# Embedding with contraction outermost over six PSUM banks, half of the first unit's convolutions on VectorE, stores by chunk, one table for Exp and Ln, and a new static order

### Which function is being tuned?

```python
h = silu(patches @ W1 + b1) @ W2 + b2            # 1152 tokens, 768 -> 256 -> 256
x = layernorm(h)
for l in range(4):
    xn = layernorm(x)
    x_inner, res = split(xn @ in_proj[l].T)      # 512 + 512
    x_inner = silu(x_inner)
    for c in range(2):
        x_inner = silu(causal_dwconv(x_inner, conv_w[l, c], conv_b[l, c]))   # 4 taps along the sequence
    dt_raw, Bm, Cm = split(x_inner @ x_proj[l].T)                            # 1 + 16 + 16
    dt = softplus(dt_raw * dt_proj_w[l] + dt_proj_b[l])
    # for each of 36 steps: h = h + dt * (h * A + x_t * B_t);  y_t = sum_n h * C_t
    y = layernorm(scan(dt, x_inner, Bm, Cm) + x_inner * D[l]) * sigmoid(res)
    x = x + y @ out_proj[l].T
h = layernorm(2 * h + gelu(x @ op1.T + b) @ op2.T + b)
out = layernorm(h + fp8(h) @ fp8(ffn).T + b)
```

### What does the change do?

The embedding's first matrix is made in groups of 11, 11 and 10 images, with the contraction's six pieces as the outer loop and six banks of PSUM (those of the scan, unused until then) holding the sums. The patches stay in memory image by image, so that TensorE reads them without a stride, and ScalarE puts the tokens in step-first order as it writes them. Weights and patches are transferred in six pieces, each with its own semaphore. In the first unit of the first layer, channel blocks 2 and 3 of both convolutions are computed on VectorE, four instructions each, in place of ScalarE and GpSimd. The stores of a unit to DRAM become one item of the order per chunk. Ahead of Exp a table that holds both Exp and Ln is named. The three step sizes of a unit lie so that one instruction makes them. All numbers of the order change, and the second step of the head's weights comes later in it.

```diff
-I0, I1, I2, D1, S12, P12, D3, S12D3, P12D3, V1, V1D2, V2, V3, V1D3, V1D23, V2D3 = range(16)
-SLOTS = 16
+I0, I1, I2, D1, S12, P12, D3, S12D3, P12D3, D2, V1, V1D2, V2, V3, V1D3, V1D23, V2D3 = range(17)
+SLOTS = 17
 A_SLOTS, U_SLOTS, K_SLOTS = (D1, P12D3 + 1), (V1, V2D3 + 1), (D1, P12 + 1)
...
-E_RANGES = [(UT * k, UT * k + UT) for k in range(UNITS)]
-SCAN_AT = {"read": (-1.47, -0.74, 1.27, 1.36, 2.05, 3.52, 4.7, 5.8),
-           "step": (-1.0, 0.63, 1.34, 2.52, 3.58, 4.39, 5.13, 5.94), "aload": (-4.67, -1.47, 1.43, 2.56),
-           "uload": (-4.24, -1.13, 1.78, 1.84)}
-POST_AT = {"yload": (-3.48, -4.09, -7.94), "ybeg": (-1.19, -1.38, -1.36), "yend": (-2.16, -2.34, -2.58),
-           "ystat": (-2.39, -2.34, -1.38), "yrstd": (-2.89, -2.12, -2.99), "ynorm": (-1.34, -1.41, -1.75),
-           "yturn": (-0.75, -0.65, -0.61), "gate": (-0.53, -0.65, -2.18), "outp": (0.99, 0.52, 1.25),
-           "xrstd": (1.63, 0.97, 0.23), "xnorm": (2.29, 1.6, 1.32), "xturn": (2.94, 4.09, 1.68), "w_post": (0.62,)}
-PRE_AT = {"hist": (-14.56,), "inx": (-12.2, -11.85, -11.03, -10.64), "conv0": (-11.88, -11.66, -10.81, -10.28),
-          "csilu0": (-11.06, -10.73, -10.04, -9.41), "conv1": (-9.68, -9.56, -9.39, -8.43),
-          "csilu1": (-9.28, -7.45, -7.35, -7.12), "ing": (-10.33, -9.62, -8.95, -7.49), "gone": (-4.43,), "projn": (-6.07,),
-          "crep": (-5.25,), "brep": (-4.71,), "zed": (-6.26,), "cb": (-6.26,), "lu": (-4.69,), "sabs": (-5.25,),
-          "sexp": (-4.92,), "sln": (-4.77,), "dt": (-4.7,), "proda": (-4.6,), "storea": (-4.8,),
-          "xnat": (-4.63, -4.43, -4.17), "prodb": (-3.82,), "iadd": (-2.53,), "storeb": (-4.34,), "storei": (-3.21,),
-          "w_in": (-6.51,), "w_x": (-6.44,), "rows": (-0.27,)}
-FIRST = 4.0
-HEAD_AT = {"hxt": -14.48, "hop1": -7.7, "hop2": -4.85, "hrstd0": -5.18, "hquant": -1.86, "hqt": 4.09, "hffn": 6.66,
-           "hrstd1": 6.52, "hout": 12.11}
-HEAD_GAP = 3.63
-EMB_AT = {"emb": -6.98, "rowst": -4.02, "hid": -5.7, "erstd": -4.76, "enorm": -3.13, "xrstd": 0.7, "xnorm": 2.42,
-          "xturn": 3.91}
-EMB_TILE = 1.48
-EMB_FROM = {0: -23.3, 3: -13.21, 6: -6.28}
+E_SEQS = [(0, 11), (11, 22), (22, 32)]
+SCAN_AT = {"read": (-1.73, -1.23, -0.43, -0.1, 2.75, 3.64, 4.75, 5.31),
+           "step": (-1.12, -0.65, -0.14, 1.46, 3.05, 4.55, 4.95, 5.72), "aload": (-1.61, -1.06, 1.27, 2.78),
+           "uload": (-1.28, -0.97, 1.18, 4.78)}
+POST_AT = {"yload": (-4.49, -4.01, -3.13), "ybeg": (-2.3, -3.12, -1.8), "yend": (-3.46, -1.75, -3.1),
+           "ystat": (-3.51, -1.87, -2.99), "yrstd": (-2.13, -1.33, -2.19), "ynorm": (-2.45, -0.82, -2.09),
+           "yturn": (-1.53, -0.57, -1.33), "gate": (0.09, -0.69, -0.7), "outp": (0.82, 0.41, 0.35),
+           "xrstd": (0.87, 2.0, 0.34), "xnorm": (1.78, 2.21, 0.55), "xturn": (4.08, 4.44, 0.99), "w_post": (0.88,)}
+PRE_AT = {"hist": (-15.59,), "inx": (-12.92, -12.09, -11.59, -11.38), "conv0": (-12.3, -11.87, -11.17, -10.57),
+          "csilu0": (-11.38, -11.31, -10.38, -9.75), "conv1": (-10.06, -10.01, -9.77, -9.74),
+          "csilu1": (-9.39, -8.99, -8.98, -8.96), "ing": (-10.44, -10.05, -9.87, -9.03), "gone": (-4.08,),
+          "projn": (-7.36,), "crep": (-6.13,), "brep": (-5.52,), "zed": (-7.07,), "cb": (-6.64,), "lu": (-5.32,),
+          "sabs": (-6.73,), "sexp": (-6.52,), "sln": (-6.37,), "dt": (-5.34,), "proda": (-4.76,),
+          "storea": (-2.55, -2.42, -2.98, -3.01), "xnat": (-5.32, -4.38, -4.24), "prodb": (-4.24,), "iadd": (-2.77,),
+          "storeb": (-1.75, -1.89, -1.5, -1.3), "storei": (-0.83, -0.98, -0.79, -0.55), "w_in": (-5.71,), "w_x": (-5.12,),
+          "rows": (0.18,)}
+FIRST = 2.69
+HEAD_AT = {"hxt": -6.96, "hop1": -4.02, "hop2": -1.21, "hrstd0": -1.7, "hquant": 2.1, "hqt": 7.63, "hffn": 11.33,
+           "hrstd1": 15.44, "hout": 16.21}
+HEAD_GAP = 3.06
+EMB_AT = {"rowst": -4.07, "hid": -7.11, "erstd": -5.8, "enorm": -3.89, "xrstd": -1.34, "xnorm": 2.23, "xturn": 3.64}
+EMB_TILE = 2.63
+EMB_FROM = {0: -26.04, 3: -13.99, 6: -7.86}
...
     def embed(k, tiles):
         t = EMB_FROM[tiles[0]]
-        for m in range(KH):
-            at(t + EMB_AT["emb"], "emb", k, m)
         if k == 0:
+            for j in range(KP):
+                at(-60, "emb", j)
+            for j in range(2 * len(E_SEQS)):
+                at(-59, "hidden", j)
             at(t + EMB_AT["rowst"], "rowst")
...
-    at(8 * (LAYERS * UNITS - 1) - 2.0, "headw")
+    at(8 * (LAYERS * UNITS - 1) + 1.0, "headw")
...
+def by_vector(l, i, c):
+    return l == i == 0 and c >= KD // 2
+def n_tap(l, i, v, c):
+    return n_conv(l, i, v, c) - KD if unit(l, i) else v * (KD // 2) + c
...
-        patch = part(KP * NTOK).rearrange("p (k q t) -> p k t q", k=KP, t=SEQ)
-        patch_halves = late[:, 0:KP * NTOK].rearrange("p (k h t) -> p k h t", k=KP, h=2)
+        patch = part(KP * NTOK).rearrange("p (k t) -> p k t", k=KP)
+        patch_halves = patch.rearrange("p k (h t) -> p k h t", h=2)
...
+        def first_conv(v, c):
+            return pads[:, 1, c, HIST:] if v == 0 else xs[:, I0 + c - KD // 2, 0:UT]
+        emb_ps = [decay[:, 0], decay[:, 1], inject[:, 0], inject[:, 1], readout[:], sums[:]]
...
-            sp.dma_start(w1_sb, w1).then_inc(emb_in, 16)
-            for h in range(2):
-                sp.dma_start(patch_halves[:, :, h, :], patches[h]).then_inc(patch_in, 16)
+            for j in range(KP):
+                sp.dma_start(w1_sb[:, j, :], w1[:, j, :]).then_inc(patch_in[j], 16)
+                sp.dma_start(patch_halves[:, j], patches.rearrange("h p k t -> p k h t")[:, j]).then_inc(patch_in[j], 16)
...
                 elif kind in ("storea", "storeb", "storei"):
-                    _, l, i = item
-                    u = unit(l, i)
+                    _, l, i, j = item
+                    u, c = unit(l, i), UC * i + j
                     made, count, landed, k = {"storea": (pa_made, 3, stored_a, slice(*A_SLOTS)),
                                               "storeb": (pb_made, 2, stored_b, slice(*U_SLOTS)),
                                               "storei": (i_step, 4, stored_i, slice(I0, I2 + 1))}[kind]
                     sp.wait_ge(made, count * (u + 1))
-                    for j in range(UC):
-                        c = UC * i + j
-                        to = yd[3 * c:3 * c + 3] if kind == "storei" else xd[c, k.start - STACK:k.stop - STACK]
-                        sp.dma_start(to.rearrange("s q d -> q s d"), xs[SEQS * j:SEQS * j + SEQS, k, :]).then_inc(landed[j], 16)
+                    to = yd[3 * c:3 * c + 3] if kind == "storei" else xd[c, k.start - STACK:k.stop - STACK]
+                    sp.dma_start(to.rearrange("s q d -> q s d"), xs[SEQS * j:SEQS * j + SEQS, k, :]).then_inc(landed[j], 16)
...
-                taken(sp, ("emb", 0, KH - 1))
-                taken(sp, ("emb", 1, KH - 1))
+                sp.wait_ge(emb_full, 2 * len(E_SEQS))
...
-                if kind == "emb":
-                    _, k, m = item
-                    a, e = E_RANGES[k]
-                    b = taken(act, item)
-                    if k == 0 and m == 0:
-                        act.wait_ge(emb_in, 6 * 16)
-                    nc.scalar.activation(h1T[:, m, a:e], dense_ps[:, b, 0:e - a], ACT.Silu,
-                                         bias=b1_sb[:, m:m + 1]).then_inc(drained[b], 1)
+                if kind == "hidden":
+                    k, m = divmod(item[1], KH)
+                    a, e = E_SEQS[k]
+                    act.wait_ge(emb_full, item[1] + 1)
+                    if item[1] == 0:
+                        act.wait_ge(emb_in, 5 * 16)
+                    nc.scalar.activation(h1T[:, m].rearrange("p (t q) -> p q t", q=SEQS)[:, a:e],
+                                         emb_ps[item[1]][:, 0:(e - a) * SEQ].rearrange("p (q t) -> p q t", t=SEQ), ACT.Silu,
+                                         bias=b1_sb[:, m:m + 1]).then_inc(emb_done, 1)
...
                 elif kind == "csilu":
                     _, l, i, v, c = item
-                    n = n_conv(l, i, v, c)
-                    acc = pads[:, 1, c, HIST:] if v == 0 else xi[:, c, :]
-                    act.wait_ge(added, (TAPS - 1) * (n + 1))
-                    nc.scalar.activation(acc, acc, ACT.Silu).then_inc(conv_done, 1)
+                    acc = held = pads[:, 1, c, HIST:] if v == 0 else xi[:, c, :]
+                    if by_vector(l, i, c):
+                        act.wait_ge(conv_step, TAPS * (v * (KD // 2) + c - KD // 2 + 1))
+                        if v:
+                            acc, held = conv_out(v, c), by_time(first_conv(v, c))
+                    else:
+                        act.wait_ge(added, (TAPS - 1) * (n_tap(l, i, v, c) + 1))
+                    nc.scalar.activation(acc, held, ACT.Silu).then_inc(conv_done, 1)
...
                         act.wait_ge(sp_done, 3 * u + 1)
+                        nc.scalar.preload_act_table_set("natural_log_exp_and_others")
```

(77 more changed lines are left out.)

### Where does the old version spend its time?

How to read it: one execution, slowest core, us unless ns; L and a number is a source line. 1 busy time by engine, 2 the same in 40 slices (tenths; PEclk the granted TensorE clock), 3 DMA queues, 4 the chain that set the end, 5 groups by cost and what they waited for, 6 DMA issues and landing times. The chain is left out here.

```text
span 923.1 us, 13070 instructions
## 1 busy us (share of the span) xinstructions
PE 759.9 (82%) x3887; PEld 339.9 (37%) x3887; DVE 696.5 (75%) x1166; ACT 559.5 (61%) x1013; POOL 572.3 (62%) x744
## 2 busy tenths in 40 slices
PE   1998677899889888898898888988988889839973
PEld 0332432433434334334343343343433434313352
DVE  5242662887978968879789688797896888957867
ACT  0047676576786677767866777678667785302132
POOL 0138486487695885876958858769588586402233
PEclk9999966899999999999999999999999999879997
DMA  7100076493784754937847549388475394684101
GB/s 269 40 30 1 17 193 157 93 229 105 179 231 116 164 141 114 234 103 182 229 115 167 138 115 235 100 186 225 115 164 142 88 234 103 149 219 108 37 24 57
DMA packets 59000, 128.05 MB, mean 139 GB/s; under 512 B 9668, under 2 KB 14324, under 8 KB 58420
## 3 DMA queue, kind: packets, MB, share of 16 engines
q1 hardware_dynamic: 58932, 127.23, 54.9%
HBM read 74.48 MB, written 52.72 MB: 138 GB/s over the span
## 5 line engine op out<-in xcount | busy, mean ns | idle before, releaser
L874 PE MATMUL dense_ps<-xT,win_sb 128*128 128x384 f32 x384 | 155.4, 532 | 53.5 <-ACT xT L705 21.8
L743 ACT ACTIVATE prods<-pads,par_sb 128x384 f32<-128x384 f32 x288 | 162.2, 605 | 37.5 <-POOL pads L613 24.7
L613 POOL TENSOR_TENSOR pads<-pads,prods 128x384 f32<-128x384 f32 x144 | 153.4, 1072 | 17.6 <-ACT prods L743 3.4
L613 POOL TENSOR_TENSOR xi<-xi,prods 128x384 f32<-128x384 f32 x144 | 142.9, 1000 | 16.8 <-ACT prods L743 2.7
L1286 DVE SCALAR_TENSOR_TENSOR late<-decay,late 128x1024 f32<-128x1024 f32 x88 | 107.1, 1217 | 15.4 <-PE decay L936 15.0
L874 PEld LDWEIGHTS dense_ps<-xT,win_sb 128*128 128x128 f32 x384 | 69.3, 199 | 133.4 <-issue 45.2
L922 PE MATMUL readout<-late,lq 128*48 128x512 f32 x384 | 107.1, 633 | 12.0 <-DVE late L1276 11.3
L1290 DVE TENSOR_TENSOR late<-inject,late 128x1024 f32<-128x1024 f32 x88 | 107.8, 1225 | 9.5 <-DVE late L1286 0.5
L947 PE MATMUL inject<-late,lu 28*64 28x512 f32 x768 | 107.1, 627 | 4.0 <-DMA late<-xd 2.3
L961 PE MATMUL sums<-late,cst_sb 128*64 128x512 f32 x272 | 97.6, 618 | 2.0 <-DVE late L1276 1.8
L936 PE MATMUL decay<-late,cst_sb 24*64 24x512 f32 x704 | 96.5, 618 | 0.8 <-DVE late L1286 0.8
(11 more groups left out here) (154 smaller groups left out, 1335.7 us busy)
## 6 DMA issues: line engine op xcount, KB each, us to landing
xd<-xs SPq DMA_DIRECT2D x48, 448.0 KB, 7.0
late<-xd SPq DMA_DIRECT2D x96, 224.0 KB
xd<-xs SPq DMA_DIRECT2D x48, 384.0 KB, 6.0
late<-xd SPq DMA_DIRECT2D x88, 192.0 KB
yd<-xs SPq DMA_DIRECT2D x48, 192.0 KB, 3.7
late<-yd SPq DMA_DIRECT2D x72, 128.0 KB, 4.2
late<-xd SPq DMA_DIRECT2D x88, 96.0 KB
win_sb<-w_in SPq DMA_DIRECT2D x4, 1024.0 KB, 7.2
```

The source lines that it names most:

```text
L613: nc.gpsimd.tensor_tensor(acc, acc, by_time(prods[:, m % CRING, :]), ALU.add).then_inc(added, 1)
L743: nc.scalar.activation(prods[:, m % CRING, :], pads[:, v, c, SEQS * k:SEQS * k + UT], ACT.Copy, scale=par_sb[:, l % 2, w + k:w + k + 1]).t ...
L874: mm = nc.tensor.matmul(dense_ps[:, b, 0:UT], win_sb[:, k, o:o + P], xT[:, k, UT * i:UT * i + UT], start=(k == 0), stop=(k == KH - 1))
```

### What were the times without the change?

| | |
|---|---|
| median of 3 runs | 925.23 us (924.74 to 926.82) |
| profiled execution | 924.92 us |
| its span in the trace | 923.1 us |
| busy: TensorE, VectorE, ScalarE, GpSimd | 759.9, 696.5, 559.5, 572.3 us |

### What was predicted before the run?

The prediction took the steady part as a pipeline with TensorE busy about nine tenths, ScalarE not the bound, and the change acting mostly ahead of it. 13 + 12 + 5 + 2 = 32 us gave 893 us, range 868 to 914.

### What happened to the run time?

The edit saved 7.4% of the run time.

The kernel takes 858.62 us (856.30 to 860.68) against 926.03 us of the kernel before beside it: a ratio of 0.926, 95% interval 0.922 to 0.931, 67 us less. The change made it faster by twice what was forecast. The profiled execution has a span of 858.9 us.

The account below looks back on a forecast made before the run.

Parts of the forecast that it names:

- the units' gain: Twelve-unit pipeline: one of two 1.28 us table loads goes per unit; with earlier stores, 5 us for the units together.
- the embedding: Ahead of the first projection: embedding starts at 6 us, ends near 35; first projection at 50 us, 13 us won.
- the first unit's convolutions: Up to x_proj: half of GpSimd's 24 adds leave, VectorE takes at most 19 us beside it; 12 us counted.
- the tail: Behind the units, at the kernel's end: 2 us counted.
- The start: Ahead of the steady pipeline, where engines wait in turn: embedding 13 us and convolutions 12 us.
- a read without a stride: Embedding on TensorE: 0.38 us a record, so 72 records take about 28 us instead of 50.
- earlier stores: In the units: counted with the removed table load in the 5 us for the units together.
- The strongest way to the other side: Eleven units behind the first: loads closer to use, 3 us more wait each, 33 us, giving 931 us; slower 0.07.

### Why was the prediction wrong: the units' gain was taken for 5 us and is 29 us?

The prediction summed 13 us for the embedding, 12 us for the first unit's convolutions, 5 us for all units together and 2 us for the tail, 32 us in all, and gave 893 us with a range from 868 to 914. The kernel takes 858.6 us, 67 us less than before. The direction was right; the time lies 9 us below the range. The largest single cause is the one that the sum left out, the new order of the static list: with the old numbers for the scan, the work ahead of it and the work behind it put back, 43 of the 67 us were lost (901.76 us).

- **The start was right, 25 us forecast.** The first x_proj left PSUM 24.7 us earlier, the second unit's 28.0 us earlier. The embedding part was forecast at 13 us: the first projection starts at 47.3 instead of 62.9 us, 15.6 us sooner, and at 48.8 us with the old order put back. The first unit's convolutions were forecast at 12 us: with all of them given back to ScalarE and GpSimd, the first x_proj came 10.3 us later and the kernel took 868.75 us, 10.1 us more (7.4 us by the profiled spans). So the sum came out closer than its parts, one of which gave more and one less. The reason given, that a read without a stride takes 0.38 us a record, is in the trace: four records of 396 columns take 1.49 us, 0.37 each, where 384 columns read with a stride of 36 elements took 16.61 / 24 = 0.69, both at a granted clock of 1.00. The Trainium skill (SBUF — State Buffer, Door 1: The DMA port swizzle, the note on SBUF cachelines) says that an access that crosses to a new 16-byte line pays a penalty, so that float32 can stride by no more than 4 elements for free; the trace agrees, 0.37 against 0.69 us.
- **The units are the step that failed.** The text treated the new order as a risk and counted 5 us for the units, because TensorE is busy in nine tenths of every slice and ScalarE is not the bound. The ten units from the second to the twelfth x_proj went from 614.6 to 585.5 us. TensorE's work in them stayed (540.5 and 537.3 us); its idle time fell from 74.1 to 48.2 us. So the idle tenth of these 615 us held 74 us, more than twice the whole forecast gain, and the list of TensorE's waits said what for: 21.1 us for a PSUM bank that ScalarE's copies of the transposed scan output held, 19.8 us for the transposed input, 17.3 us for VectorE's products.
- **The main cause of the units' gain is the new order.** With the old order put back into the changed kernel, the ten units took 618.4 us, and the wait for that bank was back at 21.8 us. With the new order put into the kernel before, both table loads kept, the ten units took 595.6 us, 19 us less than before. That kernel took 914.37 us in all, since with the old embedding the second x_proj came 14 us later than before; which of the new numbers delays it there is open.
- **The one table for Exp and Ln was worth nothing in the old order and 13 us in the new one.** In the kernel before, alone, it gave 926.72 against 923.22 us; taken out of the changed kernel, it cost 13.2 us (871.84). It took idle time off TensorE in both orders, 10 us of the ten units in the old and 5 us in the new. In the new order most of it is at one place: ScalarE empties a PSUM bank that TensorE needs behind Ln, and with both loads the matmul there waits 14.0 us in all, with one 10.4 us, then for VectorE. In the old order it is open how the load reaches the waits that are gone. What made the larger part of the difference is TensorE's busy time: the one table raised it by 14 us in the old order and lowered it by 9 us in the new (table below), the same number of matmuls at another granted clock. So ScalarE, busy for 432.7 of 585.5 us, is no bound by its share and yet sets some of TensorE's waits. The Trainium skill (ScalarE: Activation LUTs, Table sets: the hidden batching unit) says that one set holds both functions and that Ln and Exp then need one load; the trace agrees, 12 loads ahead of Exp and none ahead of Ln.
- **The text credited earlier stores; cutting them into chunks gave nothing.** With each unit's stores in a row again, all at the place of the earliest chunk, the kernel took 857.38 us. Where the rows stand in the order was not tried by itself.
- **The tail was forecast at 2 us and gave 7.** From the twelfth x_proj to the last scan update it is 10.4 us less (88.5 to 78.1 us), and VectorE's wait for the head's weights fell from 10.5 to 2.4 us, since their step now stands later in the list. With the old order put back but the head's new places kept, the wait was 3.3 us and the stretch 80.4 us; with the table alone and the head's old places, 11.9 and 88.7 us. So some 8 of the 10.4 us go with the head's places; the weights' step was not moved by itself. The head behind it takes 3.2 us more.
- **The strongest way to the other side did not come.** Loads nearer to their use were to cost 3 us a unit; no transfer stands among the longer waits of TensorE in the units.

28.0 + 29.0 + 10.4 - 3.2 = 64.2 us is the whole change of the span. The ten units of every combination of order and table, in us:

| order, table loads a unit | kernel | ten units | TensorE idle | TensorE busy | granted clock |
|---|---|---|---|---|---|
| old, two | before | 614.6 | 74.1 | 540.5 | 0.99 |
| old, one | before with one table | 618.6 | 64.1 | 554.5 | 0.96 |
| old, one | changed with the old order | 618.4 | 62.3 | 556.1 | 0.96 |
| new, two | before with the new order | 595.6 | 52.1 | 543.5 | 0.97 |
| new, two | changed without the one table | 599.5 | 53.2 | 546.3 | 0.96 |
| new, one | changed | 585.5 | 48.2 | 537.3 | 0.98 |

The new order lowers the idle time with either number of loads, by 14 to 22 us, and so does the one table in either order, by 4 to 12 us. The busy time, which follows the clock, doesn't add up in this way; why it is lowest in the first and the last row is open.

### What carries over to other kernels?

An engine that is busy for nine tenths is not full: multiply its idle tenth by the stretch's length, list its waits there, and ask which of them a new order of the static lists removes, before putting the order down as a risk. In a kernel whose engines follow fixed lists, a shorter instruction on an engine off the bound is worth what it takes off the waits of the others, not its own length: ten loads of 1.28 us took 10 us off TensorE's idle time in one order and 5 us in another. And when waits are removed, read TensorE's busy time beside its idle time: here the clock took 14 us back in the first case and gave 9 us more in the second, so that the same edit was worth 0 and 13 us.

### What did the runs show of the hardware that was not expected?

**The clock took gains back.** With one table load a unit in the old order, TensorE's idle time in ten units fell by 10 us and its busy time rose by 14 us, at a mean granted clock of 0.96 instead of 0.99. Behind a wait of 2.27 us the same four matmul records took 2.34 us in that kernel and 1.56 us, behind 2.26 us, in the kernel before. In a window of 2 us just behind the wait the granted clock was 0.50, the lower of the two levels (1.2 of 2.4 GHz), in that kernel and 1.00 in the kernel before. Why the same wait is followed by the lower level in one kernel and not in the other is open. A second such stretch is in the changed kernel without the one table: TensorE was busy for 0.99 and 0.81 us of two stretches of 2 us, and the clock was then 0.58 and 0.57 for 4 us. The Trainium skill (TensorE: Matmul & The Clock Gate, What's actually happening) says that the lower level is the default and that activity releases it; that fits the two stretches seen here, which both follow time in which TensorE had waited.

**The clock was lower where filler work went away.** From 60 to 100 us the granted clock was 1.00 in the kernel before, where the last embedding block filled 16 us of TensorE's time, and 0.61 and 0.63 in the two halves of that stretch after. With the first unit's convolutions back on ScalarE and GpSimd, and still without that block, it was 0.53 and 0.61; in two other kernels that kept the block, the kernel before with one table and the kernel before with the new order, it was 1.00 in the first half and 0.90 and 0.91 in the second. That the missing block is the reason was not tried by itself. The first x_proj's 24 records took 5.17 us instead of 2.84 us; they took 5.19 and 5.30 us in the two kernels that kept the block, so this loss does not hang on the block alone.

**A table load cost no more than its own line.** In the kernel before one ran from 415.06 us for 1.28 us, straight behind the activation that ended at 415.05 us, and the next activation began at 416.36 us. The Trainium skill (ScalarE: Activation LUTs, What ACT_TABLE_LOAD costs) adds about 1.38 us of drain to the 1.283 us; the load agrees, the drain doesn't show here.
